# The last down stage of the second half: outputs turned by transposing transfers in place of TensorE, the final unit's on TensorE tile by tile

**Trace summary.** One profiled execution on the slowest core, in us unless ns is written; L12 is line 12 of the kernel. 1 busy time (PEld: TensorE's weight loads), 2 busy tenths in 40 slices (PEclk: granted clock), 3 DMA queues, 4 the chain that ended last, 5 costly groups with the idle time before them and its releaser, 6 DMA issues.

```text
span 2492.0 us, 35928 instructions; the slowest of 8 cores (2488.9 to 2492.0 us)
## 1 busy us (share of the span) xinstructions
PE 2424.7 (97%) x11657; PEld 1130.0 (45%) x11875; DVE 1699.8 (68%) x2181; ACT 998.6 (40%) x1536; POOL 94.2 (4%) x161
## 2 busy tenths in 40 slices
PE   4999999999999999999999999999999999999998
PEld 2444444444444444444444444444444444444444
DVE  6767658757754688777665566686677447777775
ACT  5333457324444444442212234662344444444321
POOL 0000000000001100000000000000000110000000
PEclk9999999999999999999999999999999999999999
DMA  7444238452257554228762222665322862222575
GB/s 197 140 146 157 91 87 183 138 178 93 106 119 131 152 178 161 85 96 313 232 222 85 92 83 80 146 145 171 149 85 97 153 140 85 91 92 102 187 247 161
DMA packets 163523, 348.61 MB, mean 140 GB/s; under 512 B 90802, under 2 KB 123616, under 8 KB 132880
## 3 DMA queue, kind: packets, MB, share of 16 engines
q1 hardware_dynamic: 140640, 186.67, 24.9%
q0 software_dynamic: 22064, 155.45, 20.7%
q10 hardware_dynamic: 640, 4.19, 0.7%
HBM read 194.24 MB, written 61.87 MB: 103 GB/s over the span
## 4 chain that ended last, share of the span: by engine, by line
PE 93%; DMA 3%; issue 2%; DVE 1%; ACT 1%; SPq 0%; DVEq 0%; ACTq 0%
PE pq L704 48%; PE pb L704 43%; DMA xbuf<-x 1%; PE pb L780 1%; DMA vT_s<-Vb 1%; PE pq L803 1%; DMA raw<-wq 0%; DMA xpre<-x 0%; PE pb L818 0%; DMA X<-xop 0%; ACT xn_b L1408 0%; DVE snap L1006 0%; ACT attn L1378 0%; DVE snap L977 0%; PE pq L818 0%
## 5 line engine op out<-in xcount | busy, mean ns | idle before, releaser
L704 PE MATMUL pq<-X,wdf 128*128 128x512 bf16 x2824 | 640.5, 379 | 3.6 <-DMA X<-xop 0.6
L704 PE MATMUL pb<-X,wdf 128*128 128x512 bf16 x2504 | 571.3, 380 | 3.9 <-ACT snap L1272 0.8
L704 PEld LDWEIGHTS pq<-X,wdf 128*128 128x128 bf16 x2880 | 281.0, 98 | 336.8 <-issue 1.6
L704 PEld LDWEIGHTS pb<-X,wdf 128*128 128x128 bf16 x2560 | 247.9, 98 | 290.3 <-issue 4.5
L877 DVE TENSOR_TENSOR wdf<-raw 128x3072 bf16<-128x3072 bf16 (+2 forms) x184 | 341.6, 1856 | 21.2 <-DMA raw<-wq 9.5
L1232 ACT ACTIVATE raw<-raw,zp_t 128x1024 bf16<-128x1024 bf16 (+2 forms) x240 | 284.2, 1228 | 59.2 <-DVE wdf L856 59.1
L704 PE MATMUL pb<-X,raw 128*128 128x512 bf16 x1188 | 275.5, 379 | 2.0 <-ACT raw L1232 0.6
L856 DVE TENSOR_TENSOR wdf<-raw 128x2048 bf16<-128x2048 bf16 (+2 forms) x184 | 237.1, 1289 | 0.0
L704 PE MATMUL pq<-act,wdf 128*128 128x512 bf16 x1022 | 230.0, 379 | 1.8
L704 PE MATMUL pq<-X,raw 128*128 128x512 bf16 x936 | 218.1, 382 | 5.1 <-DVE X L1207 3.9
L914 DVE TENSOR_TENSOR snap<-snap,snap 128x512 f32<-128x512 f32 x184 | 127.0, 690 | 129.8 <-ACT snap L1284 124.8
(11 more groups left out here) (162 smaller groups left out, 2154.1 us busy)
## 6 DMA issues: line engine op xcount, KB each, us to landing
raw<-wg POOLq DMA_DIRECT2D x44, 1024.0 KB, 4.9
raw<-wu POOLq DMA_DIRECT2D x44, 1024.0 KB, 5.0
raw<-wd POOLq DMA_DIRECT2D x16, 1536.0 KB, 7.3
raw<-wd POOLq DMA_DIRECT2D x16, 1280.0 KB, 8.2
raw<-wq SPq DMA_DIRECT2D x16, 1024.0 KB, 6.0
raw<-wk SPq DMA_DIRECT2D x16, 1024.0 KB, 5.0
raw<-wv SPq DMA_DIRECT2D x16, 1024.0 KB, 5.1
raw<-wo SPq DMA_DIRECT2D x16, 1024.0 KB, 6.7
```

The source lines that it names most:

```text
L704: ins = e.matmul(bank_f(un) if bank is None else bank[banks(un)], weights(un, k, j), operand(un, name, j), start=(first and j == 0), stop= ...
```

**Starting point.**

- time, median of 3 runs: 2497.88 us (2493.25 to 2767.34)
- profiled execution: 2494.24 us; span of its slowest core 2492.0 us
- spans of the 8 cores: 2488.9 to 2492.0 us, granted clock 0.998 to 0.999
- PE (matmul) busy: 2424.7 us, 97%
- DVE busy: 1699.8 us, 68%
- ACT busy: 998.6 us, 40%
- chain that ended last: PE 93%, DMA 3%, issue 2%, DVE 1%, ACT 1%
- turning, L818: 256 on PE, 219 ns median of one

**Task.**

```python
xn = layernorm(x)                                  # x: (2, 8192, 2048) f32
q, k, v = xn @ Wq.T, xn @ Wk.T, xn @ Wv.T          # 2048 -> 2048, 16 heads of 128
q, k = rope(q), rope(k); q = regroup_heads(q)
attn = softmax(q k^T / sqrt(128) over the 16 heads of the same row) v
...
W  = (wq - 128) * scale[:, None]                   # for gate, up and down, wq in 0..255
ffn = down(silu(gate(xn)) * up(xn))                # 2048 -> 5632 -> 2048
out = x + attn @ Wo.T + ffn
```

**Modification.** In the second half, units 0 to 6 of the fz stage are "sent": SyncE's queue issues one transposing transfer of the whole outT (128x2048) into a new tile outR when VectorE has finished it, and VectorE adds from outR into xres, after its second sum of the next unit instead of before it. Unit 7 of the second half and all fz units of the first half are still turned on TensorE, now tile by tile of outT (512 columns); for unit 7 of the second half the first three tiles wait for the third output only, and the last for the fourth.

```diff
+    RT = [at("outR", [128, 2048], BF16, o * KB) for o in (24, 28)]
...
+    def turned(un):
+        return un.kind == "fz" and (un.c + 1 < NCH or un.op == 7)
+
+    def sent(un):
+        return un.kind == "fz" and not turned(un)
+
+
+    def turns(un):
+        return 8 * un.c + (1 if un.c + 1 == NCH else un.op + 1)
...
+        def turn_out(un):
+            e.wait_ge(v_f, 4 * un.i + 4)
+            if un.op >= 2:
+                e.wait_ge(v_y, 2 * (un.i - 1))
+            e.dma_start_transpose(view(RT[un.op % 2], 0, [[128, 16], [1, 128]]),
+                                  OT[place(un)][:]).then_inc(s_tp[un.op % 2], 16)
...
+                if sent(UNITS[base + FZ0 + k]):
+                    turn_out(UNITS[base + FZ0 + k])
                 store_last(UNITS[base + FZ0 + k])
                 if k + 2 < 8:
                     load_last(UNITS[base + FZ0 + k + 2])
...
             product(un, BC, block, 3, SA, True, True)
-            if u > 0 and UNITS[u - 1].kind == "fz":
+            if u > 0 and turned(UNITS[u - 1]):
                 transposes(UNITS[u - 1])
...
-                if w.kind == "fz":
+                if turned(w):
                     e.wait_ge(v_y, 2 * w.i + 1)
...
-            e.wait_ge(v_f, 4 * un.i + 4)
-            for h, bank, tiles in ((0, BAh[s], (2, 1)), (1, pb7[:], (0, 3))):
-                if h == 1:
-                    e.wait_ge(v_y, 2 * un.i)
+            banks_t = (BAh[s], pb7[:])
+
+            last = un.c + 1 == NCH
+            order = ((0, 1, 0), (1, 0, 1), (2, 0, 0), (3, 1, 1)) if last else ((2, 0, 0), (1, 0, 1), (0, 1, 0), (3, 1, 1))
+            for t, h, b in order:
+                if last:
+                    e.wait_ge(v_f, 4 * un.i + max(t + 1, 3))
+                else:
+                    e.wait_ge(v_f, 4 * un.i + 4)
+                    if h == 1 and b == 0:
+                        e.wait_ge(v_y, 2 * un.i)
                 for j in range(4):
-                    for b in range(2):
-                        o = tiles[b] * 512 + j * 128
-                        ins = e.transpose(bank[:, j * 256 + b * 128:j * 256 + (b + 1) * 128], ot[:, o:o + 128], eye_b[:])
-                ins.then_inc(p_tp, 1)
+                    o = t * 512 + j * 128
+                    ins = e.transpose(banks_t[h][:, j * 256 + b * 128:j * 256 + (b + 1) * 128], ot[:, o:o + 128], eye_b[:])
+                if t == 3 or t == (2 if last else 1):
+                    ins.then_inc(p_tp, 1)
...
-            if u > 0 and UNITS[u - 1].kind == "fz":
+            if u > 0 and turned(UNITS[u - 1]):
                 add_rows(UNITS[u - 1])
...
                 ot, st = OT[place(un)], ST[un.op % 2]
-                if un.op >= 2:
+                if un.op > 0 and sent(UNITS[u - 1]):
+                    add_rows(UNITS[u - 1])
+                if un.op >= 2 and turned(UNITS[u - 2]):
                     e.wait_ge(p_tp, 2 * (i - 1))
...
-            e.wait_ge(p_tp, 2 * un.i + 1)
+            if sent(un):
+
+                e.wait_ge(s_tp[un.op % 2], 16 * (un.op // 2 + 1))
+                for h, first, step in ((0, 1024, -512), (1, 0, 1536)):
+                    rows = view(XR[k], 1024 * h, [[256, 4], [128, 2], [1, 128]])
+                    e.tensor_tensor(rows, view(RT[un.op % 2], first, [[128, 4], [step, 2], [1, 128]]), rows,
+                                    ALU.add).then_inc(v_y, 1)
+                return
+            e.wait_ge(p_tp, 2 * turns(un) - 1)
```

More of the change, by code:

```diff
@@ L266, in build_program @@
     p_tp = sem("p_tp")
+    s_tp = [sem(f"s_tp{k}") for k in range(2)]
     v_y = sem("v_y")
@@ L1110, in add_rows @@
             e.wait_ge(s_res[un.op % 2], 16 * (un.i // 2 + 1))
-            e.wait_ge(p_tp, 2 * un.i + 1)
+            if sent(un):
[6 more added lines that the diff above has]
+            e.wait_ge(p_tp, 2 * turns(un) - 1)
             e.tensor_tensor(XR[k][:, 0:1024], BAh[s], XR[k][:, 0:1024], ALU.add).then_inc(v_y, 1)
-            e.wait_ge(p_tp, 2 * un.i + 2)
+            e.wait_ge(p_tp, 2 * turns(un))
             e.tensor_tensor(XR[k][:, 1024:2048], pb7[:], XR[k][:, 1024:2048], ALU.add).then_inc(v_y, 1)
```

**Predicted.** TensorE was taken to bound the changed stage; 7.8 us of turning and 0.8 us of end wait gave 8.6 us off 2498, about 9, less two more for a low profiled execution: 2487 us, range 2482 to 2494.

**Effect.** The edit cost 1.2% of the run time.

The changed kernel is not faster but about 1% slower: its ratio to the kernel before is 1.0118, 95% interval 1.0078 to 1.0157; on a second chip, beside the experiments, it was 1.0031 (1.0005 to 1.0056). Times were 2512.68 and 2535.75 us on the first chip, where the kernel before took 2493.25 to 2497.88 us. Executions of either kernel in which the cores of a die show a lower granted clock and take longer are left out of these times and ratios, and of the profiled one, in which cores 4 to 7 are such, only cores 0 to 3 are read.

What follows compares the result with a forecast made beforehand.

Steps and rivals of the forecast that it cites:

- the turning costs 1.1 us a unit on TensorE: Second half, TensorE: turning instructions between matmuls, 2469.35 to 2470.46, cost 1.1 us; taken out of seven units, 7.8 us off.
- the wait of 0.86 us at the end goes: At the end, the first add into the rows no longer waits for TensorE after the last output; 0.8 us off.
- VectorE waits about 1 us at most: Second half: VectorE reaches its add 7.6 us after the previous unit's last output, so waits about 1 us at most.
- a reserve of about 10 us: VectorE may fall behind by about 10 us before TensorE waits, its results being needed only about a unit later.
- a landing of 6 to 8 us for every turning: New transposing transfer on SyncE's queue: estimated 6 to 8 us, from 4.5 us for one of half the size.
- SyncE's loop of turning, add and store: SyncE's queue, second half: 7 + 2.4 + 7 + 1 = 17.4 us a turn, against 18.1 us a unit.
- The term for the store: In SyncE's loop, the store after VectorE's add was taken to land in about 7 us.
- The rival that the prediction named: Transfers under load 3 us longer each, SyncE's loop 23 us, VectorE 5 us behind a unit; about 2512 us; no separate chance.

**Why the prediction was wrong.**

The main cause: two transfers that the sum had taken as free of each other met, the turning on SyncE's queue and the load of the next weights on GpSimd's. A turning transfer alone took 2.0 to 6.4 us from its first packet to its last (295 cases); with half of a 1536 KB weight load or more in flight beside it, up to 26.7 us. On the core that set the end, one turning landed only after 29.2 us, VectorE stood 23.9 us before its add, TensorE then waited 12.0 us and resumed at a granted clock of 0.50, 1.2 GHz; with a second long turning it waited 20.1 us in all, and 3.6 us at the end where other cores waited 1.2 us, and the core ended at 2512.2 us where others ended at 2481 to 2486 us. With the turning made to start beside the weight load, all 16 first turnings of the stage took 6.6 to 13.7 us, where 36 without the load took 2.0 to 3.4 us. What brought the two together was the order on SyncE's queue: the turning was issued 1.35 us behind 1 MB of xres, its packets started 4.6 us after its issue, and the weight load's began 1.3 us later. With the load of xres moved behind the turning, and nothing else changed, the turnings' packets started 1.2 to 1.4 us after their issue, and the kernel was faster than the one before, ratio 0.9977 (0.9967 to 0.9987), while the changed kernel on the same chip had 1.0031 (1.0005 to 1.0056).

Point by point:

- That the turning costs 1.1 us a unit on TensorE, 7.8 us in seven units, was right. On the core where no turning was late, the products follow without a gap, 24 matmuls in 5.18 us where matmuls and turning had 6.29, and in the profiled executions cores without a long turning end at 2478 to 2487 us against 2489 to 2492 before. With the order mended the kernel took 2486.4 to 2490.3 us, which meets the forecast of 2487 us partly by luck: the sum started from 2498 us and took off 8.6 and two more, while on the second chip the kernel before took 2494.9 us in the median and the gain was about 6 us. Where the rest of the 8.6 us went was not settled.
- That the wait of 0.86 us at the end goes was right; on a core with no late turning the final add starts at 2475.48, when the last output ends.
- That VectorE waits about 1 us at most, with a reserve of about 10 us behind it: the reserve was right for a single wait (waits of 13.5, 19.0 and 23.9 us held TensorE up for 3.1, 8.1 and 12.0 us, so 10 to 12 us of each were free), the wait was wrong, and this is the step that failed. It took a landing of 6 to 8 us for every turning; the median was 5.0 us and the largest 6.2 us on a core that ran ahead, but the largest 29.2 us on the core that fell behind. The weight load, issued 1.7 us after the turning on that core, stood nowhere in the sum.
- That SyncE's loop of turning, add and store takes 7 + 2.4 + 7 + 1 = 17.4 us against 18.1 us a unit: the terms were single figures, and the 1 MB of xres, loaded ahead of the next turning, has at most the 1 us in it, while on the core that fell behind the third turning's packets started 4.6 us after its issue, behind those of xres. The term for the store was too large: its median was 4.2 to 5.5 us. A margin of 0.7 us on a loop that feeds back (a late turning makes a late add, store and load, and so the next turning later) is no margin.
- The rival that the prediction named, transfers some 3 us longer each and a loop of 23 us, was seen in its outcome when the weight load was held back until each turning had landed: 23 us a turn on the slowest core, which ended at 2499.3 us, where 2512 had been estimated. The parts were others, though: there the turnings of the loop took 10.4 to 12.6 us, 3 to 6 more than the sum had, and the stores 7.4 to 8.6 us, at most 1.6 more. The rival had been given too little weight: the range was closed at 2494 us, with a sum that came out just under a unit.

The Trainium skill, "DMA: Bandwidth & Descriptors", section on rules for kernel authors, says that a transpose next to ordinary DMAs needs nothing. That speaks of correct data; for time the runs here disagree, 2.7 us in the median alone and 9.0 us beside half a weight load or more. The same page, section on queues, rings and completion order, says that an engine alternates between its queues packet by packet. No run here shows that directly, since the trace does not tell a packet's engine. Both queues were slow together on the core that was held up: packets of 256 B took 122 ns in the mean and those of 12288 B 1965 ns, against 26 and 508 ns on another core in the stretch of the same turning. By alternation alone a 256 B packet would wait for one 12288 B packet, whose median is 0.48 us; the 9.3 us of the longest 12288 B packet is not explained by it, and what inside the engines makes the two so slow was not settled.

How a core slips can be followed one turning further back. Of the twelve cores of the changed kernel that were read, in two profiled executions, three fell behind. On these three the second turning landed 4.3 to 4.4 us after its last packet, and all 128 packets of a weight load were in flight between its first packet and its landing. On eight others it landed 0.5 us after its last packet, with at most 32 of them; on the twelfth, which waited 1.8 us and recovered, 2.8 us after, with 112. On the three the add and the stores then came later, and the next load of xres was issued 0.5 to 1.4 us ahead of the third turning, in place of 4.3 to 4.8 us on the eight. Why the first stores on these cores were followed later by the load that waits for them (6.7 us after the first store on the core that set the end, 5.1 us on another) was not settled.

**What to carry to other kernels.**

Moving work from the busiest engine to the transfer engines is worth its time only if the new transfer's place is right on its own queue and against the other queues: list what is ahead of it and what starts within its landing time, and put loads that are needed a unit later behind it. A loop of transfers that feeds back is judged by its slow cases, and on eight cores by the slowest core; a margin of less than one transfer's spread should count as none. A wait in the middle of an engine's stream is harmless while its reserve lasts (10 to 12 us here for a single wait, less for waits that follow one another) and dear after it, since TensorE, stopped for 12.0 us, also came back at half its clock (0.50).

**What the runs showed of the hardware.**

- A turning of 128x2048 bf16, 512 KB, took 2.0 us from first to last packet at its fastest, in 256 B packets: 524288 B / 2.0 us = 262 GB/s. In the median of the 295 without a weight load beside it took 2.7 us, 194 GB/s. The Trainium skill, "DMA: Bandwidth & Descriptors", section on latency and other measured facts, gives 261 GB/s for a transposing transfer with a non-contiguous middle dimension; the fastest turnings here come to the same, the median lies below it, and no run here shows whether that case is this one.
- With a turning beside a weight load of 12288 B packets, 128 GB/s were moved over 23 us, where 275 GB/s went through, in a window of 10 us, on a core on which the two ran one after the other, behind the rest of a load of xres. The weight load landed in 27.3 us on the first core and in 6.3 us on the second.
- Where a whole weight load was in flight by the time the stage's second turning landed, in the changed kernel, it landed 4.3 to 4.4 us after its last packet (three cores); with at most 32 of the load's 128 packets, 0.5 us after (eight cores).
- After a stop of 12.0 us TensorE resumed at a granted clock of 0.50; in the mean of the next 7.0 us it was 0.65, and a matmul took 0.318 us in place of 0.216 us.
